# The last head's two mask matmuls cut as 99 and 33 columns instead of 66 and 66

**Trace summary.** How to read it: one execution, slowest core, us unless ns; L and a number is a source line. 1 busy time by engine, 2 the same in 40 slices (tenths; PEclk the granted TensorE clock), 3 DMA queues, 4 the chain that set the end, 5 groups by cost and what they waited for, 6 DMA issues and landing times. The chain is left out here.

```text
span 1630.2 us, 55666 instructions
## 1 busy us (share of the span) xinstructions
PE 1541.6 (95%) x25159; PEld 1465.8 (90%) x25159; DVE 1543.3 (95%) x2068; ACT 1498.0 (92%) x1540; POOL 100.4 (6%) x81
## 2 busy tenths in 40 slices
PE   5978889999999999999999999999999999999995
PEld 5878888999999999999999999999999998999995
DVE  5689999999999999999999999999999999999996
ACT  5489999999999999999999999999999998999993
POOL 4000000010100100010100110000100101001101
PEclk9899999999999999999999999999999999999998
DMA  6768898998999999988999899989999989998860
GB/s 186 192 161 216 198 239 223 230 248 216 249 267 238 221 234 277 253 224 219 271 245 249 217 249 244 269 214 246 229 264 236 251 205 261 261 235 224 214 161 15
DMA packets 371248, 369.01 MB, mean 226 GB/s; under 512 B 275904, under 2 KB 301376, under 8 KB 371008
## 3 DMA queue, kind: packets, MB, share of 16 engines
q1 hardware_dynamic: 369968, 364.89, 88.6%
q10 hardware_dynamic: 1040, 0.52, 0.1%
HBM read 293.80 MB, written 4.46 MB: 183 GB/s over the span
## 5 line engine op out<-in xcount | busy, mean ns | idle before, releaser
L1023 PE MATMUL psum<-weights,maskB 128*128 128x132 f16 x12288 | 1403.3, 223 | 0.0
L1020 PE MATMUL psum<-weights,edge_cols 128*128 128x264 f16 x4096 | 1139.2, 278 | 41.5 <-DVE maskB L765 40.7
L1023 PEld LDWEIGHTS psum<-weights,maskB 128*128 128x128 fp8e4 x12288 | 1052.2, 98 | 65.2
L1028 PE MATMUL psum<-weights,maskB 128*128 128x66 f16 x4096 | 802.2, 196 | 0.0
L1026 PE MATMUL psum<-weights,maskB 128*128 128x66 f16 x4096 | 794.0, 194 | 0.0
L903 ACT ACTIVATE below<-s_first,steep 128x1024 fp8e4<-128x1024 f32 x672 | 706.9, 1139 | 29.1 <-DVE maskB L765 27.8
L903 ACT ACTIVATE below<-hbig,steep 128x1024 fp8e4<-128x1024 f32 x672 | 705.3, 1139 | 28.6 <-DVE maskB L765 27.6
L765 DVE TENSOR_TENSOR maskB<-below,edge_cols 128x2048 uint16<-128x2048 uint16 x512 | 623.3, 1217 | 44.2 <-ACT below L903 19.9
L1020 PEld LDWEIGHTS psum<-weights,edge_cols 128*128 128x128 fp8e4 x4096 | 401.3, 98 | 49.3 <-DVE maskB L765 29.4
L1028 PEld LDWEIGHTS psum<-weights,maskB 128*128 128x128 fp8e4 x4096 | 400.3, 98 | 0.1
L1026 PEld LDWEIGHTS psum<-weights,maskB 128*128 128x128 fp8e4 x4096 | 395.1, 96 | 0.0
(11 more groups left out here) (97 smaller groups left out, 379.7 us busy)
## 6 DMA issues: line engine op xcount, KB each, us to landing
region<-in_adj_dram SPq DMA_DIRECT2D x256, 1024.0 KB, 7.6
s_first<-sd_scratch SPq DMA_DIRECT2D x16, 512.0 KB, 6.5
hbig<-sd_scratch SPq DMA_DIRECT2D x16, 512.0 KB, 6.0
edge_cols<-region SPq DMA_TRANSPOSE x256, 7.9
x_res<-in_x_dram SPq DMA_DIRECT2D x8, 512.0 KB, 7.6
out_dram<-x_res SPq DMA_DIRECT2D x16, 256.0 KB, 6.8
weights<-in_x_dram SPq DMA_DIRECT2D x7, 512.0 KB, 7.1
weights<-in_x_dram ACTq DMA_DIRECT2D x1, 512.0 KB, 4.1
```

Source lines behind the costliest of these rows:

```text
L1020: nc.tensor.matmul(acc_u[it][:, ::2], edge_cols[:, group % 2, j, cols], weights_all[:, k, ::2], start=False, stop=False, skip_group_check= ...
L1023: nc.tensor.matmul(acc[it][:, h::H], maskB[:, t % NMASK, h, cols], w[:, h::H], start=False, stop=False, skip_group_check=True)
L1028: last = nc.tensor.matmul(acc[it][:, H - 1:2 * H:H], mB, w[:, H - 1::3 * H], start=False, stop=False, skip_group_check=True)
```

**Old kernel.**

- time, median of 3 (lowest to highest): 1631.96 us (1627.72 to 1634.51)
- profiled execution: time / span: 1631.96 us / 1630.2 us
- PE (matmul) busy: 1541.6 us, 95% of the span
- PEld (weight load) busy: 1465.8 us, 90%
- DVE (VectorE) busy: 1543.3 us, 95%
- ACT (ScalarE) busy: 1498.0 us, 92%
- POOL (GpSimd) busy: 100.4 us, 6%
- mean granted TensorE clock: 0.99 of full speed

**Computes.**

```python
h = (x @ W).reshape(n, heads, head_dim)
src = jnp.einsum('nhd,d->nh', h, a[:head_dim, 0])
dst = jnp.einsum('nhd,d->nh', h, a[head_dim:, 0])
e = src[:, :, None] + dst.T[None, :, :]
e = jnp.where(e > 0, e, ALPHA * e)
mask = adj[:, None, :] > 0
e = jnp.where(mask, e, NEG_INF)
attn = jax.nn.softmax(e, axis=-1)
out = jnp.einsum('nhm,mhd->nhd', attn, h)
out = out.reshape(n, heads * head_dim)
mu = jnp.mean(out, axis=-1, keepdims=True)
var = jnp.var(out, axis=-1, keepdims=True)
out = (out - mu) / jnp.sqrt(var + LN_EPS) * gamma + beta
# around it: h = max(layernorm(x), 0);  x = x + layer(h, adj)
```

**Change tried.** For head 3 the two matmuls of a tile and step are cut otherwise. `w` has 16 groups of 33 columns for a step, the accumulator `acc[it]` 15; group 15 of `w` goes onto group 7 of `acc[it]`, beside group 7 of `w`. Before, one matmul took groups 7 and 11, the other groups 3 and 15 (onto 3 and 7), 66 columns each. After, the first takes groups 3, 7 and 11 (99 columns) and the second group 15 alone (33 columns). The count of matmuls, of weight loads and of columns stays the same.

```diff
@@ -1019,14 +1019,10 @@
                                                  skip_group_check=True)
                         nc.tensor.matmul(acc_u[it][:, ::2], edge_cols[:, group % 2, j, cols], weights_all[:, k, ::2], start=False, stop=False,
                                          skip_group_check=True)
-                        for h in range(H - 1):
-                            nc.tensor.matmul(acc[it][:, h::H], maskB[:, t % NMASK, h, cols], w[:, h::H], start=False, stop=False,
-                                             skip_group_check=True)
-                        mB = maskB[:, t % NMASK, H - 1, cols]
-                        nc.tensor.matmul(acc[it][:, 2 * H - 1::H], mB, w[:, 2 * H - 1:3 * H:H], start=False, stop=False,
-                                         skip_group_check=True)
-                        last = nc.tensor.matmul(acc[it][:, H - 1:2 * H:H], mB, w[:, H - 1::3 * H], start=False, stop=False,
-                                                skip_group_check=True)
+                        for h in range(H):
+                            mB = maskB[:, t % NMASK, h, cols]
+                            nc.tensor.matmul(acc[it][:, h::H], mB, w[:, h:4 * H - 1:H], start=False, stop=False, skip_group_check=True)
+                        last = nc.tensor.matmul(acc[it][:, 2 * H - 1], mB, w[:, 4 * H - 1], start=False, stop=False, skip_group_check=True)
                         if k == NT - 1 and it < IB - 1:
                             last.then_inc(tile_done, 1)
                     last.then_inc(masks_used, 1)
```

**Predicted.** The prediction took TensorE, nearly balanced with VectorE and ScalarE, to set the pace of most steps: 41 us added, about 5 and some 10 us absorbed, about 26 us left, so 1658 us, rounded down to 1656 us; range 1630 to 1682 us.

**Effect.** Run time went up by 0.61%.

The changed kernel takes 1642.09 us (median, 1637.92 to 1643.47), the kernel before 1631.96 us (1627.72 to 1635.34): ratio 1.0061, 95% interval 1.0044 to 1.0080. It is slower by 10 us, in the direction that was forecast; the size is 42% of the 24 us forecast.

The account below looks back on a forecast made before the run.

Parts of the forecast that it names:

- Step 1: Head 3's matmuls on TensorE: 99 columns take about 45 ns, 33 columns 25 ns, 10 ns over its share; 41 us in all.
- Step 2: Rest of TensorE's tile: counts and columns stay the same, so only head 3's matmuls add time, 41 us over 4096 tiles.
- Step 3: TensorE's waits for masks absorb part of the 41 us: about 5 us up to 300 us, some 10 us behind it.
- the early term: Up to 300 us, where VectorE is busy 197.1 us from 100 to 300: TensorE's waits absorb about 5 us.
- later term: Behind 300 us: roughly half of TensorE's 1.6% idle time, some 10 us, absorbs added matmul time.
- Step 4: In the loop's steps, TensorE's pace is close to the end's pace for about 460 of the 512 steps.

**Why the direction was right and the size wrong.**

The main cause of the measured 10 us: TensorE's work for a tile rose from 355.7 to 365.2 ns, 39 us in all, because the 33-column matmul costs about what a 66-column one costs; and 30 of these 39 us went into time that TensorE had spent waiting for masks. The surplus, the time of late tiles above the median tile, fell from 62.7 to 33.2 us, and the loop over all tiles grew from 1519.3 to 1528.7 us.

Step 1, a narrow matmul does not get cheap with its columns: right in kind, 3.3 ns too low for the narrow one. The prediction put 99 columns at 45 ns and 33 columns at 25 ns, against 30 + 30 before, and so 10 ns more per tile and 41 us. Measured were 45.9 and 28.3 ns. With the narrow matmul cut to 17 columns it still took 28.4 ns, widened to 66 columns 30.0 ns, and ahead of the wide one 30.6 ns. The Trainium skill, "TensorE: Matmul & The Clock Gate", section "Wait — 56ns, not 53.3ns?", has starts never closer than about 25 ns; the trace agrees that there is such a floor and puts it at 28 to 31 ns in this stream, where every matmul brings a weight load of its own.

Step 2, nothing else changes in the tile: not so, but by luck the sum held. Head 3 took 14.1 ns more, not 10; the 264-column matmul behind it took 111.9 ns instead of 115.8. Together with some tenths at the other places that makes 9.5 ns, 39 us.

Step 3, what TensorE's waits absorb: this is the step that failed, in its later part. The prediction let 5 us vanish up to 300 us and half of the 1.6% idle time behind it, 10 us, so 15 us in all, which leaves 26 us; it then rounded down by 2 us for the early steps, which it had already counted. The runs showed 29.5 us absorbed. In the first block, about up to 300 us, TensorE got 4.9 us of new work and the block grew by 0.7 us, so the early term was about right. Behind it TensorE got 34 us and the time grew by 8.7 us: 25 us were absorbed, not 10.

Two readings were wrong in that later term. The idle time of PE was taken from its busy share, 1.6% or about 21 us behind the first block, though a matmul's record runs on into the wait behind it; by the starts the waits there were about 33 us (39.9 us of surplus, some 6 of them extra matmuls at the start of each block). And "half" was a guess without a row: about three quarters of these 33 us went. The waits there were short, with three mask buffers between the engines: the list of waits behind 295 us has 42 of them before, 22.3 us in all and 1.4 us at most, and 10 with 5.7 us after. In steps 24 to 31 of blocks 1 to 7, where VectorE finishes the rows of the block before, the surplus went from 11.2 to 1.3 us; the reading that a slower TensorE no longer catches up with the masks there fits this, but no run took that work away. In the first block, where a step takes VectorE longer than TensorE, the waits stayed for the most part (22.8 to 19.1 us of surplus).

Step 4, TensorE's pace is close to the end's pace for about 460 of the 512 steps: too strong. With VectorE relieved of three quarters of its conversion of adjacency rows (which spoils the edges) the same edit cost 27.3 us (1604.63 to 1631.92), not 10, with tile prices within 1 ns of the full kernels'. So VectorE's load was most of the cover. Even there 13 us were absorbed: some 4 in the first block, which took 196.0 us with either cut while ScalarE was busy 200.00 of 200 us, and 9 behind it, where VectorE, and with it the masks, waited for the transposed edges from the DMA (79.8 us of VectorE's waits, 52.0 with the dearer tile). How much of a tile's price the kernel feels rises along a series of kernels that differ only in the last matmuls of a tile, all with VectorE's full work (the one with 99 columns alone leaves out the 33-column matmul, the one with 99 + 66 widens it):

```
last matmuls of a tile     tile ns   surplus us   loop us   median us
99 alone                   338.7     119.3        1504.7    1619.4
66 + 66                    355.7      62.7        1519.3    1632.0
99 + 33                    365.2      33.2        1528.7    1642.1
99 + 66                    370.0      28.9        1544.0    1655.1
```

From the first row to the second TensorE's work grows by 70 us and the loop by 15 (21%); from the second to the third by 39 and 9.4 (24%); from the third to the fourth by 20 and 15 (78%). The loop is read in one execution each; by the medians the shares are 18%, 26% and 66%, in the same order. The prediction used 63% (26 of 41 us) at a place where a quarter held. With the measured quarter its own 41 us would have given 10 us.

What stays open: whether the 28 to 31 ns are the weight load, the issue, or both. No run changed the load alone. And why the edge matmul is cheaper behind a 33-column matmul was measured, not explained.

**What to carry to other kernels.**

When a matmul that brings its own weights has to be cut, keep the pieces from getting narrow: at the same count and the same columns, 99 + 33 cost 74 ns where 66 + 66 cost 60, because the small piece pays for nearly 66 columns anyway. Where three engines are busy over 90%, price a change in two separate steps, the engine's own work from the distances between starts, and then, stage by stage, how much of it the existing waits can take. Where another engine set the step (the first block here), nearly all of 4.9 us disappeared; in the rest, where TensorE waited only now and then, 25 of 34. A bound for the second step is the total of the waits, here about 55 us (62.7 us of surplus less some 7 of extra matmuls), counted from the starts.

**What the runs showed of the hardware.**

- fp16 matmuls against 128x128 fp8 weights, each with its own load, at full clock (granted clock 1.00), from start to start: 17 columns 28.4 ns, 33 columns 28.3 to 30.6, 66 columns 30.0, 99 columns 45.3 to 45.9, 132 columns 59.4 to 60.6. From 66 to 264 columns (111.7 to 115.8 ns) the price rises nearly in step with the columns; from 66 to 17 it hardly falls.
- The place of a matmul shifts its price by some ns: 33 columns took 28.3 ns behind 99 columns and 30.6 ns behind 132; the 264-column matmul took 115.8 ns behind 66 + 66, 114.1 behind 99 + 66, 113.1 behind 99 alone and 111.7 to 111.9 behind 99 + 33, 99 + 17 or 33 + 99.
- Where another engine sets the step, a dearer tile is nearly free: in the first block the step went from 3.211 to 3.221 us though TensorE's part of it rose by 0.076 us. VectorE set it there: with a quarter of its conversion of adjacency rows left, the block's 64 steps took 196.0 us instead of 205.5, and then ScalarE was busy 200.00 of 200 us.
